# A state-space block with a quantised feed-forward layer on eight cores: x1's sum and norm in a PSUM bank, GpSimd's late low parts in quarters, new orders on four engines

## The diff under test

The last group's `add_out` writes its sum to PSUM bank `bA` in place of `acc`, and the norm reads `bA` (statistics and last operation) and writes `acc`. The matmuls of `keep_going` after the last output projection go to `bT_[1]` in place of `bA`. GpSimd's `ffn_lo` of units from NE = 4 on is four instructions of 256 columns. All four engines' lists are in a new order, with the same steps; the extract shows some places of some hundred.

```diff
@@ add_out (VectorE)
-                dve.scalar_tensor_tensor(out=acc[:, :], in0=bB[:, :], scalar=rs[:, g:g + 1], in1=acc[:, :], op0=ALU.mult, op1=ALU.add
+                to = bA[:, :] if g == G - 1 else acc[:, :]
+                dve.scalar_tensor_tensor(out=to, in0=bB[:, :], scalar=rs[:, g:g + 1], in1=acc[:, :], op0=ALU.mult, op1=ALU.add
@@ x1_normed (VectorE)
-                layernorm(acc[:, :], acc[:, :], S["dve_ln1"], S["dve_x1"], S["pool_r1"])
+                layernorm(bA[:, :], acc[:, :], S["dve_ln1"], S["dve_x1"], S["pool_r1"])
@@ ffn_lo (GpSimd)
-                    pool.tensor_tensor(slot[:, 1, :], raw_unit(f), slot[:, 0, :], ALU.subtract).then_inc(S["pool_Fl"], 1)
+                    parts = 1 if f < NE else 4
+                    for q in range(parts):
+                        us = slice(q * U // parts, (q + 1) * U // parts)
+                        low = pool.tensor_tensor(slot[:, 1, us], raw_unit(f)[:, us], slot[:, 0, us], ALU.subtract)
+                    low.then_inc(S["pool_Fl"], 1)
@@ TensorE's order, the end
-            keep_going(bA, 30)
+            keep_going(bT_[1], 30)
             x1_transposed()
-            keep_going(bA, 10)
+            keep_going(bT_[1], 10)
             gate_up_high()
             x1_sums()
+            scale_rows(12)
             gate_up_low()
-            scale_rows(12)
...
             scale_rows(19)
+            down(2)
+            scale_rows(20)
             gate_up(5)
-            scale_rows(20)
-            down(2)
             down(3)
@@ TensorE's order, a group in the middle
-            item(3, 5)
-            y_diag(1, 1)
-            hid_tokens(2, 5)
             item(3, 6)
             item(3, 7)
+            project_out(1, 0)
             y_channels(1, 1)
-            project_out(1, 0)
+            project_out(1, 1)
             decay_logs(2, 3)
-            project_out(1, 1)
+            y_past(2, 0)
+            hid_tokens(2, 3)
+            item(3, 8)
             hid_tokens(2, 6)
@@ VectorE's order, the end
-            hidden(2)
             scaled(14)
             scaled(15)
+            scaled(16)
+            hidden(2)
+            scaled(17)
+            ffn_lo(12)
+            ffn_lo(14)
             hidden_lo(2)
-            scaled(16)
-            ffn_lo(12)
-            scaled(17)
-            ffn_lo(14)
@@ GpSimd's order, the start
             x_rstd(0)
-            rows_picked()
+            x_rstd(1)
             triangle()
-            x_rstd(1)
-            triangles_bf16()
             split_unit(0)
             x_rstd(2)
             x_rstd(3)
+            triangles_bf16()
```

More of the change, by code:

```diff
@@ L1478, in _ @@
             h_hi(2)
-            mv_rows(0)
+            split_unit(1)
             w_dt_hi()
             h_hi(3)
-            split_unit(1)
+            mv_rows(0)
+            tap(0, "h0")
+            split_unit(2)
+            tap(0, "h1")
             decay_rates()
-            split_unit(2)
-            tap(0, "h0")
             split_unit(3)
-            tap(0, "h1")
             tap(0, "h2")
@@ L1519, in _ @@
             silu(0, "h4")
-            x2_hi(0, 1)
[L1521 to L1525, removed]
+            silu(0, "h5")
+            silu(0, "h6")
+            tap(1, "h1")
+            silu(0, "h7")
+            mv_rows(1)
+            x2_hi(0, 1)
             split_bc(0)
@@ L1528, in _ @@
             hi("p", 1, 6)
+            x2_hi(0, 2)
             silu(1, "h0")
             tap(1, "h3")
-            x2_hi(0, 2)
             silu(1, "h1")
-            silu(1, "h2")
-            hi("p", 1, 5)
             x2_hi(0, 3)
             past_scores_hi(0)
+            hi("p", 1, 5)
             tap(1, "B")
-            hi("p", 1, 8)
+            silu(1, "h2")
+            silu(1, "h3")
+            tap(1, "C")
             decays(0, 0)
             decays(0, 1)
-            tap(1, "C")
+            m_hi(0, 0)
             x2_hi(0, 4)
-            m_hi(0, 0)
-            own_hi(0, 0)
+            hi("p", 1, 8)
+            tap(1, "h4")
+            m_hi(0, 1)
             hi("p", 1, 7)
-            decays(0, 2)
-            tap(1, "h4")
             tap(1, "h5")
             x2_hi(0, 5)
-            m_hi(0, 1)
+            decays(0, 2)
+            decays(0, 3)
             hi("p", 2, 0)
-            decays(0, 3)
-            silu(1, "h3")
+            silu(1, "B")
+            silu(1, "C")
+            own_hi(0, 0)
             own_hi(0, 1)
             silu_gate(1, 0)
-            hi("p", 2, 1)
-            silu(1, "B")
-            silu(1, "C")
             tap(1, "h6")
             silu(1, "h4")
+            hi("p", 2, 1)
+            silu(1, "h5")
             hi("o", 0, 1)
+            tap(1, "h7")
             hi("p", 2, 3)
-            tap(1, "h7")
-            silu(1, "h5")
             hi("p", 2, 2)
+            split_bc(1)
+            x2_hi(1, 0)
+            silu_gate(1, 1)
             m_hi(0, 2)
[L1567 to L1572, removed]
             m_hi(0, 3)
             hi("o", 0, 0)
+            tap(2, "h0")
+            hi("p", 2, 4)
+            silu(1, "h6")
+            silu(1, "h7")
             tap(2, "h1")
+            hi("p", 2, 6)
             y_hi(0, 0)
-            hi("p", 2, 4)
-            hi("p", 2, 6)
+            x2_hi(1, 1)
             tap(2, "h2")
-            silu(1, "h7")
-            x2_hi(1, 1)
             silu(2, "h0")
@@ L1584, in _ @@
             decays(1, 0)
+            past_scores_hi(1)
+            x2_hi(1, 2)
             tap(2, "h3")
-            past_scores_hi(1)
             hi("o", 0, 2)
+            hi("o", 0, 3)
             m_hi(1, 0)
             tap(2, "B")
-            x2_hi(1, 2)
+            ffn_hi(0)
+            y_hi(0, 1)
             square(0)
-            hi("o", 0, 3)
             decays(1, 1)
             tap(2, "C")
-            y_hi(0, 1)
-            m_hi(1, 1)
-            x2_hi(1, 3)
-            decays(1, 2)
             hi("p", 2, 5)
             tap(2, "h4")
+            x2_hi(1, 3)
+            scale_part(0)
+            decays(1, 2)
+            x2_hi(1, 4)
+            m_hi(1, 1)
             hi("p", 2, 8)
+            hi("p", 2, 7)
             tap(2, "h5")
-            x2_hi(1, 4)
+            decays(1, 3)
+            silu(2, "h2")
+            silu(2, "h3")
+            hi("p", 3, 0)
             own_hi(1, 0)
-            decays(1, 3)
-            hi("p", 2, 7)
-            hi("p", 3, 0)
-            silu(2, "h2")
-            x2_hi(1, 5)
+            scale_part(1)
             silu_gate(2, 0)
             hi("p", 3, 1)
+            tap(2, "h6")
+            silu(2, "B")
             m_hi(1, 2)
-            tap(2, "h6")
+            zero_terms_hi()
+            ffn_hi(1)
             tap(2, "h7")
+            own_hi(1, 1)
             hi("o", 1, 1)
-            silu(2, "h3")
-            silu(2, "B")
-            ffn_hi(1)
+            silu(2, "C")
+            x2_hi(1, 5)
+            hi("p", 3, 3)
+            silu(2, "h4")
+            split_bc(2)
             x2_hi(2, 0)
-            own_hi(1, 1)
-            hi("p", 3, 3)
-            scale_part(0)
             silu_gate(2, 1)
+            tap(3, "h0")
             hi("p", 3, 2)
-            m_hi(1, 3)
-            hi("o", 1, 0)
-            tap(3, "h0")
-            silu(2, "C")
-            silu(2, "h4")
-            tap(3, "h1")
-            split_bc(2)
-            silu(2, "h5")
-            hi("p", 3, 4)
-            silu(2, "h6")
-            hi("p", 3, 6)
-            x2_hi(2, 1)
+            hi("o", 1, 0)
+            silu(2, "h5")
+            silu(2, "h6")
+            tap(3, "h1")
+            hi("p", 3, 4)
+            x2_hi(2, 1)
+            m_hi(1, 3)
             tap(3, "h2")
@@ L1674, in _ @@
             tap(3, "h6")
+            silu(3, "h1")
+            hi("p", 4, 1)
+            scale_part(2)
+            silu(3, "h2")
+            silu(3, "h3")
+            x2_hi(2, 4)
+            silu(3, "B")
+            m_hi(2, 2)
+            silu(3, "C")
+            tap(3, "h7")
             split_bc(3)
-            hi("p", 4, 1)
+            silu(3, "h4")
+            own_hi(2, 1)
+            m_hi(2, 3)
             x2_hi(2, 5)
-            m_hi(2, 2)
-            tap(3, "h7")
-            scale_part(1)
-            ffn_hi(2)
-            m_hi(2, 3)
-            own_hi(2, 1)
+            silu(3, "h5")
             hi("o", 2, 1)
+            hi("p", 4, 3)
+            x2_hi(3, 0)
+            tap(4, "h0")
             silu_gate(3, 1)
-            hi("p", 4, 3)
-            silu(3, "h5")
             silu(3, "h6")
-            tap(4, "h0")
-            x2_hi(3, 0)
             hi("p", 4, 2)
+            silu(3, "h7")
             past_scores_hi(3)
-            silu(3, "h7")
             hi("o", 2, 0)
@@ L1727, in _ @@
-            hi("p", 4, 8)
-            silu_gate(4, 0)
-            silu(4, "C")
             own_hi(3, 0)
             hi("p", 4, 7)
+            silu(4, "h3")
+            silu_gate(4, 0)
+            hi("p", g5, 0)
+            ffn_hi(2)
+            tap(4, "h6")
```

(276 more changed lines are left out.)

651 lines of the change are left out of this document (308 added, 343 removed).

## The program it belongs to

```python
# x: (2, 512, 512); 128 heads of 64, 8 groups of 16 heads, state 128, chunks of 128
h    = x * rsqrt(mean(x * x) + 1e-5) * norm_w
proj = h @ in_proj_w.T                       # gate 8192 | hidden, B, C 10240 | dt 128
hBC  = silu(causal_conv4(proj[hBC]) + conv_b)
dt   = softplus(proj[dt] + dt_bias);  A = -exp(A_log)
y    = chunked scan over (hid * dt, A * dt, B, C) + Dp * hid
y    = y * silu(gate);  y = y * rsqrt(mean over each group of 1024 + 1e-5) * gnorm_w
x1   = layernorm(x + x + y @ out_proj_w.T)
gate, up, down = (int - zero) * scale        # groups of 128 rows; 512 x 1792, 512 x 1792, 1792 x 512
out  = layernorm(x1 + (silu(x1 @ gate) * (x1 @ up)) @ down)
```

## Baseline

| | before |
|---|---|
| median of 3 runs | 452.18 us (452.02 to 452.63) |
| profiled execution, its own time | 452.45 us |
| its span | 450.5 us |
| busy: PE, DVE, ACT, POOL | 433.9, 370.9, 372.4, 371.5 us |
| TensorE's granted clock, 12 to 400 us | 1.00 |
| the same, 400 to 410, 410 to 420, 420 to 430 us | 0.83, 0.91, 0.92 |
| PE busy, 380 to 390, 390 to 400, 410 to 420 us | 8.54, 7.93, 7.98 us |
| GpSimd's low part of a weight, 128x1024 (L2825) | 104 times, mean 2,155 ns |
| GpSimd's low part of the masked scores, 128x512 (L2832) | 32 times, mean 1,158 ns |

### One profiled run, no edit

How to read it: one execution, slowest core, us unless ns; L and a number is a source line. 1 busy time by engine, 2 the same in 40 slices (tenths; PEclk the granted TensorE clock), 3 DMA queues, 4 the chain that set the end, 5 groups by cost and what they waited for, 6 DMA issues and landing times.

```text
span 450.5 us, 9109 instructions; the slowest of 8 cores (447.3 to 450.5 us)
## 1 busy us (share of the span) xinstructions
PE 433.9 (96%) x3163; PEld 253.3 (56%) x3163; DVE 370.9 (82%) x626; ACT 372.4 (83%) x600; POOL 371.5 (82%) x258
## 2 busy tenths in 40 slices
PE   8899999999999999999999999999999999888994
PEld 6854554555555555555555454655555555467683
DVE  3389997989867987797889677977898899868993
ACT  4689999989889898899989899989899899706430
POOL 5578697899978999999898899989989999951430
PEclk9999999999999999999999999999999999989899
DMA  7875965754664437564456758436545453346100
GB/s 199 189 236 169 196 205 156 199 161 134 174 196 147 145 115 204 161 220 144 140 188 145 219 163 257 133 103 180 196 134 163 128 147 132 113 157 210 44 7 24
DMA packets 24382, 71.35 MB, mean 158 GB/s; under 512 B 6020, under 2 KB 7086, under 8 KB 24338
## 3 DMA queue, kind: packets, MB, share of 16 engines
q1 hardware_dynamic: 24338, 70.78, 53.4%
HBM read 70.09 MB, written 0.67 MB: 157 GB/s over the span
## 4 chain that ended last, share of the span: by engine, by line
PE 83%; DVE 4%; ACT 4%; issue 4%; POOL 2%; DMA 1%; SPq 0%; POOLq 0%; DVEq 0%; ACTq 0%
PE bank L492 23%; PE bank L494 23%; PE bank L493 23%; PE bank L644 5%; PE bank L693 1%; PE bank L772 1%; PE bank L619 1%; DMA hid<-x 1%; POOL wr L2825 1%; DVE btmp L1997 1%; ACT mv L1422 1%; PE bank L488 1%; ACT wr L1232 1%; DVE fst L2152 1%; DVE acc L2261 1%
## 5 line engine op out<-in xcount | busy, mean ns | idle before, releaser
L2825 POOL TENSOR_TENSOR wr<-wst,wr 128x1024 bf16<-128x1024 f32 x104 | 222.9, 2155 | 15.6 <-ACT wr L1232 15.4
L1997 DVE SCALAR_TENSOR_TENSOR hid<-bank,cparam,hid 128x509 f32<-128x509 f32 (+2 forms) x192 | 141.5, 745 | 28.8 <-ACT hid L1261 25.6
L1232 ACT ACTIVATE wr<-wst 128x1024 bf16<-128x1024 f32 x104 | 108.3, 1053 | 2.4 <-PE bank L494 2.4
L492 PE MATMUL bank<-hT,wr 128*128 128x512 bf16 (+1 forms) x304 | 108.9, 363 | 1.4 <-DVE btmp L1997 1.0
L493 PE MATMUL bank<-hT,wr 128*128 128x512 bf16 (+1 forms) x304 | 109.0, 362 | 0.0
L494 PE MATMUL bank<-hT,wr 128*128 128x512 bf16 (+1 forms) x304 | 108.9, 362 | 0.0
L2841 POOL TENSOR_TENSOR x<-x2f,x 128x512 bf16<-128x512 f32 x48 | 56.6, 1181 | 8.5 <-ACT x L1333 8.5
L1261 ACT ACTIVATE hid<-bank,cparam 128x512 f32<-128x512 f32 x64 | 49.8, 778 | 15.3 <-PE bank L494 13.7
L494 PEld LDWEIGHTS bank<-hT,wr 128*128 128x128 bf16 x304 | 29.7, 98 | 32.1
L492 PEld LDWEIGHTS bank<-hT,wr 128*128 128x128 bf16 x304 | 29.7, 98 | 31.7 <-DVE btmp L1997 1.4
L493 PEld LDWEIGHTS bank<-hT,wr 128*128 128x128 bf16 x304 | 29.8, 98 | 29.1
(11 more groups left out here) (292 smaller groups left out, 959.1 us busy)
## 6 DMA issues: line engine op xcount, KB each, us to landing
wst<-w_in SPq DMA_DIRECT2D x72, 512.0 KB, 4.5
wst<-w_out SPq DMA_DIRECT2D x32, 512.0 KB, 4.4
fst<-wgu SPq DMA_DIRECT2D x8, 512.0 KB, 6.4
wst<-wgu SPq DMA_DIRECT2D x6, 512.0 KB, 4.9
fw<-sgu SPq DMA_DIRECT2D x4, 512.0 KB, 8.2
wst<-wdn SPq DMA_DIRECT2D x4, 512.0 KB, 4.2
fst<-wdn SPq DMA_DIRECT2D x3, 512.0 KB, 5.6
hid<-x SPq DMA_DIRECT2D x4, 256.0 KB, 6.1
```

The lines of the kernel that those rows point to most:

```text
L492: pe.matmul(out_ap, a_hi, b_hi, start=first, stop=False)
L1232: act.activation(wr[:, 0, n % RS, :], wst[:, r % RW, :], ACT.Copy).then_inc(S["act_Wh"], 1)
L1997: dve.scalar_tensor_tensor(out=o, in0=src, scalar=cparam[:, g, i, 3 - d:4 - d], in1=o, op0=ALU.mult, op1=ALU.add).then_inc(S[("dve_tap1", ...
L2825: pool.tensor_tensor(wr[:, 1, n % RS, :], wst[:, RAW_AT["unit", n] % RW, :], wr[:, 0, n % RS, :], ALU.subtract).then_inc(S["pool_Wl"], 1)
```

## Expected

TensorE was taken to bound the middle, and to wait for chains over VectorE in the last 55 us. Norm, hidden low parts, orders and quarters' cost summed to 452.2 - 1.6 - 1.0 - 0.3 + 0.3 = 449.6 us, range 447.3 to 451.9.

## Measured

The kernel now needs 0.56% less time.

| | before | changed |
|---|---|---|
| median of the runs | 452.4 us, lowest 452.02 | 449.67 us (449.27 to 450.33, 4 runs) |
| ratio, 95% interval | | 0.9944 [0.9924, 0.9963] |
| profiled execution: time, span | 452.45, 450.5 us | 449.27, 447.3 us |
| spans of the eight cores | 447.3 to 450.5 us | 446.0 to 447.3 us |

The change makes the kernel 0.56% faster, 2.5 us of 452.2.

A forecast was written before the change was run, and what follows sets the result against it.

The forecast's parts named there:

- TensorE bounds the groups, and there is little to get there: Between 50 and 360 us TensorE is busy 308 of 310 us, so new orders can hand back about 3 us at most.
- The norm loses 1.6 us, by the PSUM bank: At x1's norm, input in PSUM cuts the last operation from 2.33 to about 0.75 us, whatever GpSimd does: 1.6 us less.
- The quarters bring 1.0 us at the low parts of the hidden activations: VectorE's two hidden low parts, 2.51 us, get in after about 0.7 us of GpSimd's work: 1.0 to 1.5 spared, 1.0 counted.
- The quarters cost time where TensorE waits for the last one: Each GpSimd instruction carries an estimated 160 ns, so a late unit's low part ends 0.5 us later; 0.3 in the sum.
- The new orders bring 0.3 us: The new orders leave TensorE's work in the middle as it is; 0.3 us gain counted for them and the start.
- The strongest way to the other side: New orders delay operations TensorE needs, some 0.5 us in each of eight groups, giving 453.5 us; chance of slower 0.10.

## Review

### Why the forecast of the time held, and where its terms did not

The main cause of the measured 2.5 us is that VectorE no longer stands still for a whole low part of GpSimd, at x1's norm above all. There its last operation fell from 2.33 to 0.81 us. With GpSimd's late low parts in quarters, and nothing else changed, the kernel took 448.93 us against 452.05 (ratio 0.9933), no less of a gain than the whole change brought (0.9944; the intervals overlap). With the new orders alone, and neither the quarters nor the PSUM bank, it took 451.28 us, and the operation 2.33 us again.

The gain in the time also goes through TensorE's clock, which had no term in the forecast. In the profiled executions a core that kept its clock between 400 and 430 us took 447.7 us before and 446.8 us after on average, 0.9 us less, and the slowest core 450.5 and 447.3 us, 3.2 us less: the larger part of the change's gain is on cores that lost clock before and did not after. With the quarters alone four cores still lost clock, and the gain is on both kinds of cores, 446.0 us on average for those that kept it and 447.0 us for the slowest.

- **TensorE bounds the groups, and there is little to get there.** This held. TensorE was busy for 308 of 310 us between 50 and 360 us both before and after.
- **The norm loses 1.6 us, by the PSUM bank.** The mechanism and the size at the norm held: from the last sum's start to x1 it took 4.89 us before and 3.38 us after, 1.5 us less. The kernel with the PSUM bank alone gained 1.2 us (450.81 against 452.05). The credit was given to the PSUM bank alone, and that was wrong. With the quarters and the input still in SBUF the same operation took 0.88 us. On top of the quarters the PSUM bank brought 0.07 us in the trace and 0.3 us in the medians (448.93 to 448.62), within the noise. The prediction wrote that with quarters VectorE gets in after about 0.7 us of GpSimd's work, and did not apply it to the norm. The Trainium skill, SBUF — State Buffer, section "SBUF: two separate sides", says that GpSimd shares a pair of ports with those VectorE operations that use two ports or read two inputs from SBUF beside a GpSimd operation that reads it, and that whichever starts first holds the pair for its whole instruction while the other blocks; the trace agrees, with 2.33 us beside one GpSimd instruction of 2.12 us and 0.88 us beside four.
- **The quarters bring 1.0 us at the low parts of the hidden activations.** With the quarters alone this held in size: the first two low parts fell from 2.51 to 1.53 us, and behind the norm a core at full clock took 47.3 us in place of 48.2. In the whole change it was not the quarters. The new orders put these two operations where GpSimd is idle, and with the new orders and GpSimd's whole low parts they already took 0.41 and 0.42 us. Behind the norm a core at full clock took 47.8 us there and 47.7 us in the changed kernel.
- **The quarters cost time where TensorE waits for the last one**, 0.5 us in the prediction's words and 0.3 us in its sum, which gives no reason for the smaller number. A unit's low part grew from 2.13 to 2.56 us, and to 3.5 us where VectorE got in between. The time shows no cost of it: with the quarters alone the kernel took 3.1 us less.
- **The new orders bring 0.3 us.** This step failed. On the old code they brought 0.8 us (451.28 us, ratio 0.9984), more than the forecast. On top of both code changes they brought nothing: 0.9944 with them and 0.9930 without. Whether they cost something there stays open, as the intervals overlap. The forecast had one small term where there are two opposite effects. Up to the norm they cost: from TensorE's first matmul of line L504 of the kernel, which all kernels reach after the same 236 matmuls, to the last group's sum they take 372.8 to 372.9 us in place of 372.3 to 372.4. TensorE's idle time in this stretch is the same (3.2, and 3.1 to 3.2 us), so it is not new waits, and what it is stays open. Behind the norm they keep the clock up: with both code changes in place it fell on 8 of 16 cores with the old order, at about 1.5 us each, and on none of 16 with the new, though cores at full clock are 0.3 us slower. Over all the executions behind the ratios of these four kernels, a core's mean clock was 0.993 or lower in 33 of 128 cases with the old order and in 2 of 64 with the new. The two kernels with one half each measured 0.9918 (old order up to the norm, new order behind it) and 0.9962 (the opposite halves), the two outermost of the four.
- **The strongest way to the other side**, new orders that cost 0.5 us in each of eight groups, did not come about. The whole cost in the groups was 0.5 us.

That 449.6 us met 449.67 so closely is luck. The prediction's terms for the two code changes come to 2.3 us (1.6 + 1.0 - 0.3); with both of them and the old orders the kernel took 3.2 us less by the ratio (0.9930, 2.5 to 3.8 us by its interval). The new orders, counted as a gain of 0.3 us, then took the time from 448.62 to 449.67 us. The two misses cancelled. The range of 447.3 to 451.9 us would have held with or without the new orders.

### What to carry to other kernels

Look in a timeline for VectorE operations from SBUF to SBUF that end just after a long GpSimd instruction: cut GpSimd's instruction first, since one such cut serves every VectorE operation beside it, while a PSUM operand cures one. Time the parts of a compound change apart: here the code changes alone brought as much as the whole or more, and the new orders helped the old code and not the new. When something arrives later, count the waits over the whole stretch before naming one of them as the reason: two new waits stood out here, and the sum had not changed. Where the slowest of eight cores is the metric, compare the cores' clocks as well: a fall on some cores cost 1.1 to 2.7 us here.

### What the runs showed of the hardware

A VectorE operation with its input in SBUF took 2.33 us beside one GpSimd instruction of 2.12 us and 0.88 us beside quarters of it, and ended 0.28 us behind the GpSimd instruction in both cases. With the input in PSUM it took 0.81 us in either case. The blocking goes both ways: GpSimd's four quarters took 2.56 us alone and 3.5 to 3.6 us when VectorE got in between.

TensorE's granted clock fell to half (1.2 GHz) for a few microseconds on some cores and not on others in one execution of one program. Between 410 and 430 us it did so only in kernels with the old order behind the norm, on 20 of 40 cores, after or during four waits of TensorE within 3 us (0.64, 0.21, 0.25 and 0.21 us); the 20 cores that kept their clock had the same four waits. With the new order it fell on none of 24. Between 400 and 410 us it fell only in the two kernels whose norm took 4.9 us, where TensorE stood idle for 1.7 us ahead of x1's transposes, on 3 of 16 cores, and on none of the 48 others. That these waits are the cause is read from this pattern and not shown; no run filled them with other matmuls.
